# Splitting the state update of a gated recurrence into a kept and an added term, with its loop written out

## The diff under test

The state is kept as two terms, (1 - z) * h (kept) and z * hh (added), each with a high and a low f16 part, and TensorE multiplies U by each of them for R and Z: 24 matmuls a gate instead of 12. The kept term is formed on VectorE behind the reset product, its high part's products follow the H product of the same step (in program order they open the next one), and the added term's come when tanh is done. The scan is replaced by two products, two subtractions and an addition, and the f32 state is summed behind the parts. Of the three `condition0` calls, one stands ahead of the H product in steps 0 and 1 of a chunk each and one behind it in step 0; `project0` moves from steps 1 to 6 to steps 2 to 7. The loops of all three engines are written out.

```diff
--- before.py
+++ after.py
@@ -144,14 +144,15 @@
         rhh, rhl, rh32 = sb("rh_hi", [P, K * B], F16), sb("rh_lo", [P, K * B], F16), temp(K * B)
         gr, gz = sb("gr", [P, K * B]), sb("gz", [P, K * B])
 
-        fma_m, fma_ab = (temp(2 * K * B).rearrange("p (j s) -> p j s", s=2) for _ in range(2))
+        h_new, h_kept, h_added = (temp(K * B) for _ in range(3))
 
 
 
         cell_mul, cell_add, cells = (stage[:, 0, n * 4 * K * B:(n + 1) * 4 * K * B].rearrange("p (j s) -> p j s", s=4)
                                      for n in range(3))
         fg_sum, o_sum = sb("fg_sum", [P, 2 * K, B]), sb("o_sum", [P, K, B])
-        hs32, hs16 = temp(4 * K * B).rearrange("p (i j s) -> p i j s", i=2, s=2), sb("hs16", [P, K * B, 2], F16)
+        hs32, kept_parts = temp(2 * K * B).rearrange("p (i j) -> p i j", i=2), sb("kept_parts", [P, 2, K * B], F16)
+        kept_hi, kept_lo = kept_parts[:, 0, :], kept_parts[:, 1, :]
         h32 = stage[:, 1, 0:CH * K * B].rearrange("p (k n) -> p k n", k=K)
         zeros, eps, mark = sb("zeros", [P, T]), sb("eps", [P, 1]), sb("mark", [P, 8])
         tcell = sb("tcell", [P, K * B])
@@ -189,8 +190,9 @@
         r_psum, z_psum, hh_psum = sem("r_psum"), sem("z_psum"), sem("hh_psum")
         r_sig, z_sig, hh_tanh = sem("r_sig"), sem("z_sig"), sem("hh_tanh")
         rh_hi_ready, rh_32_ready, rh_lo_ready = sem("rh_hi_ready"), sem("rh_32_ready"), sem("rh_lo_ready")
-        h_hi_ready, h_32_ready, h_lo_ready = sem("h_hi_ready"), sem("h_32_ready"), sem("h_lo_ready")
-        zh_ready, x1_added = sem("zh_ready"), sem("x1_added")
+        added_hi_ready, added_32_ready, added_lo_ready = sem("added_hi_ready"), sem("added_32_ready"), sem("added_lo_ready")
+        kept_hi_ready, kept_lo_ready = sem("kept_hi_ready"), sem("kept_lo_ready")
+        h_32_ready, x1_added = sem("h_32_ready"), sem("x1_added")
 
         last_info, x0_hi_ready, x1_hi_ready = sem("last_info"), sem("x0_hi_ready"), sem("x1_hi_ready")
         x1_ready, last_psum, last_gates, last_norm, last_decay, sgc_ready, hidden_ready = (sem(n) for n in (
@@ -394,23 +396,29 @@
                 for u in range(CH):
                     t = t0 + u
                     R, Z, H = (RZH[c % 2][g][:, u] for g in range(3))
-                    h16 = hs16[:, :, 1]
-                    pe.wait_ge(h_hi_ready, t + 1)
-                    gate_products(R, U0h, U0l, h16, 0, "hi")
-                    pe.wait_ge(h_lo_ready, t + 1)
+                    pe.wait_ge(kept_hi_ready, t + 1)
+                    gate_products(R, U0h, U0l, kept_hi, 0, "hi")
+                    gate_products(Z, U0h, U0l, kept_hi, 1, "hi")
+                    pe.wait_ge(added_hi_ready, t + 1)
+                    gate_products(R, U0h, U0l, hh_, 0, "hi")
+                    pe.wait_ge(kept_lo_ready, t + 1)
+                    gate_products(R, U0h, U0l, kept_lo, 0, "lo")
+                    pe.wait_ge(added_lo_ready, t + 1)
                     gate_products(R, U0h, U0l, hl_, 0, "lo").then_inc(r_psum, 1)
-                    gate_products(Z, U0h, U0l, h16, 1, "hi")
+                    gate_products(Z, U0h, U0l, hh_, 1, "hi")
+                    gate_products(Z, U0h, U0l, kept_lo, 1, "lo")
                     gate_products(Z, U0h, U0l, hl_, 1, "lo").then_inc(z_psum, 1)
                     ahead = c < T // CH - 1
-                    if ahead and 1 <= u <= 3 * K:
-                        project0(c + 1, (u - 1) // K, (u - 1) % K)
+                    if ahead and u < 2:
+                        condition0(c + 1, 2 * u)
+                    if ahead and u >= 2:
+                        project0(c + 1, (u - 2) // K, (u - 2) % K)
                     pe.wait_ge(rh_hi_ready, t + 1)
                     gate_products(H, U0h, U0l, rhh, 2, "hi")
                     pe.wait_ge(rh_lo_ready, t + 1)
                     gate_products(H, U0h, U0l, rhl, 2, "lo").then_inc(hh_psum, 1)
-                    if ahead and u < 2:
-                        for g in ((0, 1), (2,))[u]:
-                            condition0(c + 1, g)
+                    if ahead and u == 0:
+                        condition0(c + 1, 1)
                     if c >= 1 and 1 <= u <= 3 * K:
                         if c == 1 and u == 1:
                             pe.wait_ge(stage_free, W1_PIECES)
@@ -426,10 +434,7 @@
             pe.wait_ge(u0_ready, 1)
             for c in range(2):
                 chunk0(c * CH, c)
-            with pe.Fori(PAIR, T - 2 * PAIR + 1, PAIR) as t0:
-                for c in range(2):
-                    chunk0(t0 + c * CH, 2 + c)
-            for c in range(T // CH - 2, T // CH):
+            for c in range(2, T // CH):
                 chunk0(c * CH, c)
 
             pe.wait_ge(x1_ready, 1)
@@ -602,7 +607,7 @@
                     act.wait_ge(r_psum, t + 1)
                     nc.scalar.activation(gr[:, :], R, ACT.Sigmoid, scale=UNSCALE).then_inc(r_sig, 1)
                     act.wait_ge(z_psum, t + 1)
-                    nc.scalar.activation(fma_m[:, :, 1], Z, ACT.Sigmoid, scale=UNSCALE).then_inc(z_sig, 1)
+                    nc.scalar.activation(gz[:, :], Z, ACT.Sigmoid, scale=UNSCALE).then_inc(z_sig, 1)
                     if u == 0 and c >= 1:
                         act.wait_ge(x1_added, t0)
                         x1_high(t0 - CH)
@@ -611,7 +616,7 @@
                             act.wait_ge(in_x[0], 16)
                         x0_high(t0 + 2 * CH, c)
                     act.wait_ge(hh_psum, t + 1)
-                    nc.scalar.activation(fma_ab[:, :, 0], H, ACT.Tanh, scale=UNSCALE).then_inc(hh_tanh, 1)
+                    nc.scalar.activation(h_new, H, ACT.Tanh, scale=UNSCALE).then_inc(hh_tanh, 1)
                     if c >= 1 and u >= 2:
                         if c == 1 and u == 2:
                             act.wait_ge(in_late, IN_LATE)
@@ -628,10 +633,7 @@
                 chunk0(c * CH, c)
             for i in range(1, N_LOADS):
                 act.wait_ge(in_x[i], 16)
-            with act.Fori(PAIR, T - 2 * PAIR + 1, PAIR) as t0:
-                for c in range(2):
-                    chunk0(t0 + c * CH, 2 + c)
-            for c in range(T // CH - 2, T // CH):
+            for c in range(2, T // CH):
                 chunk0(c * CH, c)
 
             act.wait_ge(x1_added, T)
@@ -712,7 +714,6 @@
             nc.vector.memset(zeros[:, :], 0.0)
             nc.vector.memset(eps[:, :], EPS)
 
-            nc.vector.memset(fma_m, 0.0)
             for t in (decay_m, decay_a, info, kept, one_first, chunk_f, chunk_one):
                 ins = nc.vector.memset(t[:, :, :], 0.0)
             then_wait(ins)
@@ -720,8 +721,10 @@
             nc.vector.memset(chunk_one[:, :, 0], 1.0)
             nc.vector.memset(suffix[:, K * B * (CH + 1):], 1.0)
             nc.vector.memset(hs32, 0.0).then_inc(h_32_ready, 1)
-            nc.vector.memset(hs16[:, :, :], 0.0).then_inc(h_hi_ready, 1)
-            nc.vector.memset(hl_, 0.0).then_inc(h_lo_ready, 1)
+            nc.vector.memset(kept_hi, 0.0).then_inc(kept_hi_ready, 1)
+            nc.vector.memset(kept_lo, 0.0).then_inc(kept_lo_ready, 1)
+            nc.vector.memset(hh_, 0.0).then_inc(added_hi_ready, 1)
+            nc.vector.memset(hl_, 0.0).then_inc(added_lo_ready, 1)
             dve.wait_ge(in_w0, 16)
             dve.wait_ge(w0_hi, 1)
             nc.vector.scalar_tensor_tensor(flat4(W0l), stage_w0, SPLIT_SCALE, flat4(W0h), ALU.mult, ALU.subtract)\
@@ -753,11 +756,6 @@
             dve.wait_ge(u0_hi, 1)
             nc.vector.scalar_tensor_tensor(flat4(U0l), stage_u0, SPLIT_SCALE, flat4(U0h), ALU.mult, ALU.subtract)\
                 .then_inc(u0_ready, 1)
-
-            def fma(out_):
-                return nc.vector.tensor_tensor_scan(out_, flat3(fma_m), flat3(fma_ab), 0.0,
-                                                    ALU.mult, ALU.add)
-
 
             def x1_lo(t):
                 return nc.vector.tensor_tensor(x1_parts[:, 1], X[:, :, bass.ds(t * B, CC)], x1_parts[:, 0], ALU.subtract)
@@ -870,37 +868,37 @@
             def chunk0(t0, c):
                 for u in range(CH):
                     t = t0 + u
-                    h, new = hs32[:, u % 2, :, 1], hs32[:, (u + 1) % 2]
+                    h, new = hs32[:, u % 2], hs32[:, (u + 1) % 2]
                     dve.wait_ge(r_sig, t + 1)
                     nc.vector.tensor_tensor(rhh[:, :], gr[:, :], h, ALU.mult).then_inc(rh_hi_ready, 1)
                     nc.vector.tensor_tensor(rh32, gr[:, :], h, ALU.mult).then_inc(rh_32_ready, 1)
                     dve.wait_ge(rh_32_ready, t + 1)
                     nc.vector.tensor_tensor(rhl[:, :], rh32, rhh[:, :], ALU.subtract).then_inc(rh_lo_ready, 1)
-
                     dve.wait_ge(z_sig, t + 1)
-                    nc.vector.scalar_tensor_tensor(fma_ab[:, :, 1], fma_m[:, :, 1], 1.0, h, ALU.subtract, ALU.mult,
-                                                   reverse0=True).then_inc(zh_ready, 1)
+                    for dst in (h_kept, kept_hi):
```

(22 more changed lines are left out.)

## The computation

```python
xz = seq @ W_z; xr = seq @ W_r; xh = seq @ W
vz = video @ C_z + b_z; vr = video @ C_r + b_r; vh = video @ C + b
def step(h, xs):
    xzt, xrt, xht = xs
    z = sigmoid(xzt + h @ U_z + vz)
    r = sigmoid(xrt + h @ U_r + vr)
    hh = tanh(xht + r * h @ U + vh)
    h_new = (1.0 - z) * h + z * hh
    return (h_new, h_new)
```

## Baseline

| what | value |
|---|---|
| median of 3 runs | 1245.21 us (1243.91 to 1245.81) |
| the profiled execution's own time | 1246.16 us |
| its span | 1244.1 us |
| mean granted TensorE clock | 0.993 |
| TensorE busy | 1109.2 us (89%), 24226 matmuls |
| VectorE busy | 1000.5 us (80%), 5063 instructions |
| ScalarE busy | 621.4 us (50%), 3070 instructions |
| instruction queues | 2.26 MB (1.88 and 0.38) |

### Its profile

How to read it: one execution, slowest core, us unless ns; L and a number is a source line. 1 busy time by engine, 2 the same in 40 slices (tenths; PEclk the granted TensorE clock), 3 DMA queues, 4 the chain that set the end, 5 groups by cost and what they waited for, 6 DMA issues and landing times.

```text
span 1244.1 us, 59127 instructions
## 1 busy us (share of the span) xinstructions
PE 1109.2 (89%) x24226; PEld 1000.5 (80%) x24226; DVE 1000.5 (80%) x5063; ACT 621.4 (50%) x3070; POOL 29.2 (2%) x44
## 2 busy tenths in 40 slices
PE   5888888898889888886479999999999999999975
PEld 5777777787778777775479888999898899999964
DVE  4688888888888888888878888878888877777788
ACT  3444444444444444444356666666666666666631
POOL 0000000000000000000000000000000000000035
PEclk9999999999999999999999999999999999999988
DMA  5100000000000000000000000000000000000002
GB/s 188 28 24 17 25 25 25 13 25 25 25 13 25 25 25 13 25 23 23 2 2 4 3 3 3 3 3 4 3 3 3 3 3 3 3 3 3 3 10 60
DMA packets 10081, 22.48 MB, mean 18 GB/s; under 512 B 1976, under 2 KB 4160, under 8 KB 9920
## 3 DMA queue, kind: packets, MB, share of 16 engines
q1 hardware_dynamic: 9920, 20.22, 5.6%
HBM read 18.12 MB, written 2.10 MB: 16 GB/s over the span
## 4 chain that ended last, share of the span: by engine, by line
PE 76%; DVE 15%; ACT 4%; issue 4%; DMA 1%; SPq 0%; DVEq 0%; ACTq 0%
PE bank L334 24%; PE bank L493 15%; PE bank L502 14%; PE bank L312 9%; PE bank L463 6%; PE bank L457 6%; DVE hs L758 4%; ACT pre L614 4%; DVE X L1165 1%; DVE pre L769 1%; DVE rh_hi L875 1%; DVE X L953 1%; PE bank L379 1%; DVE X L891 1%; DVE pre L758 1%
## 5 line engine op out<-in xcount | busy, mean ns | idle before, releaser
L502 PE MATMUL bank<-Sh,early 128*128 128x256 f16 x1136 | 234.0, 276 | 15.6 <-DVE early L1040 15.6
L493 PE MATMUL bank<-early,Sh 128*128 128x128 f16 x2272 | 236.4, 221 | 4.3 <-DVE early L983 4.3
L334 PE MATMUL bank<-hs,early 128*128 128x8 f16 x4096 | 186.8, 169 | 54.1 <-DVE hs L758 51.3
L334 PEld LDWEIGHTS bank<-hs,early 128*128 128x128 f16 x4096 | 148.9, 105 | 94.5 <-DVE hs L758 90.2
L493 PE MATMUL bank<-early,Sl 128*128 128x128 f16 x1136 | 206.8, 221 | 0.0
L493 PEld LDWEIGHTS bank<-early,Sh 128*128 128x128 f16 x2272 | 184.3, 99 | 6.5 <-DVE early L983 6.1
L683 ACT ACTIVATE early<-bank,eb1s 128x128 f32<-128x128 f32 x568 | 171.0, 357 | 33.7 <-DVE early L1040 19.1
L457 PE MATMUL bank<-h_parts,Sl 128*128 128x8 f16 x3072 | 152.3, 167 | 20.3 <-DVE h_parts L1019 19.7
L457 PEld LDWEIGHTS bank<-h_parts,Sl 128*128 128x128 f16 x3072 | 119.0, 97 | 50.9 <-DVE h_parts L1019 37.1
L502 PE MATMUL bank<-Sl,early 128*128 128x256 f16 x568 | 156.4, 275 | 0.0
L655 ACT ACTIVATE stage<-fg_sum 128x32 f32<-128x32 f32 x256 | 59.5, 233 | 164.2 <-DVE fg_sum L1003 164.0
(11 more groups left out here) (151 smaller groups left out, 2357.2 us busy)
## 6 DMA issues: line engine op xcount, KB each, us to landing
stage<-in_split SPq DMA_DIRECT2D x32, 384.0 KB, 3.2
X<-in_xT SPq DMA_DIRECT2D x4, 512.0 KB, 8.5
out<-rows_last SPq DMA_DIRECT2D x16, 128.0 KB, 2.4
pre<-in_w SPq DMA_DIRECT2D x1, 768.0 KB, 4.3
pre<-in_c SPq DMA_DIRECT2D x1, 768.0 KB, 6.7
pre<-in_u SPq DMA_DIRECT2D x1, 768.0 KB, 7.4
early<-in_eb SPq DMA_DIRECT2D x1, 640.0 KB, 3.7
stage<-in_split SPq DMA_DIRECT2D x1, 256.0 KB, 3.2
```

The costliest lines, as they stand in the source:

```text
L334: last = nc.tensor.matmul(psum[:, m, :], w[:, gate, k, m * P:(m + 1) * P], a[:, k * B:(k + 1) * B], start=False, stop=False, skip_group_ch ...
L493: last = nc.tensor.matmul(out_, w[:, m, cols], x[:, h, k, :], start=k == 0 and n == 0, stop=k == K - 1 and n == 2)
L502: last = nc.tensor.matmul(acc, part[:, t % 2, j, :], w[:, m, f * D:(f + 1) * D], start=f == 0 and n == 0, stop=False, skip_group_check=True)
```

## Timing with the edit

The edit cost 0.64% of the run time.

| what | before | after |
|---|---|---|
| median of 4 runs each | 1244.56 us (1243.79 to 1245.81) | 1252.64 us (1251.33 to 1254.39) |
| ratio, 95% interval | | 1.0064 (1.0049 to 1.0079) |
| profiled execution, span | 1246.16, 1244.1 us | 1252.64, 1250.2 us |
| first to last reset sigmoid of the first recurrence | 561.7 us | 567.7 us |
| TensorE matmuls | 24226 | 30370 |

The kernel became slower by about 8 us. The two profiled executions differ by 6.1 us of span, and the first recurrence alone by 6.0 us; the rest of the kernel did not move.

What follows compares the result with a forecast made beforehand. One latency chain was taken to bound the first recurrence, with TensorE bounding about six steps of eight. Gains of 7 us over 32 chunks, about 10 us with the loop edge, less 2 us for VectorE, gave 1237 us, range 1226 to 1254.

Steps and rivals of the forecast that it cites:

- Chain shortened by plain products in place of the scan: First recurrence, VectorE to TensorE behind tanh: 0.61 us becomes 0.53, so an unhindered step loses 0.08 us.
- a step with both projections: First recurrence: 60 small products and 12 projections need 2.16 us of TensorE against 2.11 us of latency chain; TensorE-bound.
- The sum: TensorE work of a step with both projections: 60 x 0.026 + 12 x 0.048, given as 2.16 us.
- the 0.01 that went into the forecast: Gain in us taken for each TensorE-bound step of the first recurrence, those with both projections.
- About six steps of eight are so: Per chunk of the first recurrence, about six steps are TensorE-bound and gain 0.01 us; the other two keep 0.08 us.
- 17.31 (17.53 - 0.22): Gain per chunk of the first recurrence: 6 x 0.01 + 2 x 0.08 = 0.22 us, 7 us over 32 chunks.
- Loop edge: First recurrence: unrolling removes the edge, 2.39 against 2.19 us, 14 times, 2.8 us.
- VectorE, 2 us: First recurrence: 2 us taken off the gain, for three more VectorE instructions a step and spare work starting later.
- The strongest way to a slower kernel: First recurrence, TensorE full: holds add 0.1 us on 192 steps, less 2.8 us, about 1261 us; slower at 0.23.

Runs made afterwards that it cites:

- the split kernel: The changed kernel with the hardware loops of the kernel before put back on TensorE, ScalarE and VectorE, all else as changed: 1301.71 us, ratio 1.0455.

## Afterwards

### Why the prediction was wrong

The main cause of the slowdown: with 24 more small products a step (8 columns each) TensorE's own issue takes 2.24 us, and most steps of the recurrence run at that pace, where the latency chain of the kernel before needed 2.19 us. Shown by leaving out eight of the products that TensorE works through while tanh runs, off the chain: the kernel took 1234.2 us instead of 1252.6 us. Leaving out four gave 1235.4 us. Against the kernel before with its loop written out as well, 1243.1 us, the split alone costs about 9.5 us.

- Chain shortened by plain products in place of the scan: forecast from 0.61 to 0.53 us between VectorE's instruction behind tanh and the start of TensorE's work on the low part of the state, and a step of 2.11 us. Mechanism right: with TensorE relieved the stretch took 0.55 us and most steps 2.13 to 2.15 us. In the changed kernel itself it took 0.65 us, since TensorE was not free.
- The step that failed: "a step with both projections then needs 60 x 0.026 + 12 x 0.048 = 2.16 us of TensorE". The sixty products held, 0.0267 us each: in the changed kernel twelve weight loads from the added term's first on start over 0.32 us (401.65 to 401.97). The projections (twelve matmuls of 64 columns a step) were mis-sized. Six of them and the sixteen products behind take 0.75 us between weight loads in the changed kernel with its hardware loops put back (304.52 to 305.27 us), so a projection takes (0.75 - 16 x 0.0265) / 6 = 0.054 us, not 0.048; the chain of waits gives 0.34 / 6 = 0.057 us, in the kernel before too. I had taken 0.34 us of loading less the last load's own time, but loads run ahead of the matmuls, and the group's end there is not when the next group can run: there the six loads start within 0.27 us (304.52 to 304.79), and the sixteen behind them need 0.48. Twelve projections are 0.65 to 0.68 us instead of 0.58, and the step is 2.24 us.
- The sum was also added up wrong: its terms come to 2.14 us, not 2.16, and against 2.19 us the gain of a full step would have been 0.05 us by the one and 0.03 by the other, not the 0.01 that went into the forecast. These slips brought the forecast nearer to the result, by luck. In truth a full step loses 0.05 us, and so the sign turned.
- "About six steps of eight are so": six are, the five with both projections at 2.24 us and one at 2.22 that has a gate condition in place of one of them. The two steps without the second layer's projection were to keep 0.08 us each. One of them ran at 2.14 us. The other took 2.20 us, and it took 2.20 us with eight products fewer as well, so there it is not TensorE's work that sets the time: TensorE waited for the reset product in it, which began 0.28 us after the reset sigmoid (393.38 to 393.66) instead of 0.22 (402.27 to 402.49). A chunk came to 17.77 us where 17.31 (17.53 - 0.22) was forecast.
- Loop edge (the jump back at the end of a pass), 2.8 us: right in size for the kernel before, which gained 2.1 us when its loop alone was written out. Left out of the sum were five longer steps, 2 us together. In four of them TensorE stood with nothing recorded that it waited for; that fetching the written-out code is the cause was not shown.
- VectorE, 2 us: no sign of it beyond the one step of 2.50 us. All its instructions stayed in the runs with fewer products, and those reached the chain's pace.
- The sum by the trace: the 31 chunks behind the first lose 7.2 us, about 0.23 each; less 0.4 for the first chunk (no second-layer projections, steps of about 2.14 us), plus 2 of longer steps, less 2.8 of edges, is 6.0 us, as measured between the first and the last reset sigmoid.
- The strongest way to a slower kernel had been named rightly, TensorE full, but priced as an accident, a hold that adds 0.1 us to 192 steps; it was the ordinary case, at 0.05 us a step.

The clock fell to the 1.2 GHz level in the changed kernel's profile, which invites a wrong reading. The changed kernel with its loops put back ran the same 2.24 us steps at the 2.4 GHz level, and the one run of the changed kernel that held a mean granted clock of 0.993 took 1251.3 us, beside 1252.6 to 1254.4 us at 0.744. At most a microsecond or three hang on it, and one run can't say more.

The Trainium skill, page "TensorE: Matmul & The Clock Gate", section "Wait — 56ns, not 53.3ns?", says that successive matmuls never start less than about 25 ns apart, however few columns they have; the trace agrees, 0.026 us for 8 columns. By the formula of the same section for back-to-back matmuls at the full clock, 64 columns would take about 29 ns, an estimate; here they took 0.054 us at that level, with a weight load before each, and the measurement decides.

### What to carry to other kernels

When a change buys latency with more work on an engine, first add up that engine's issue for a whole period, from starts of back-to-back groups where nothing waits, and set it beside the period; where the sum comes as near to the period as 2.16 to 2.19 us, an error of 0.07 to 0.10 us in one term decides the sign. Price small matmuls by start-to-start over several groups, not by a group's loading time less its tail; an engine that waits 0.1 us a step can still look full in a view of busy time. And where work is taken off a full engine, only the part down to the next limit pays: leaving out four products a step gained 17 us, leaving out four more 1 us.

### What the runs showed of the hardware

The loop was no detail of the change. With 36 small products a step, writing it out was worth 2.1 us (1245.2 to 1243.1); with 60, it was worth 49 us (1301.7 to 1252.6). TensorE's instruction queue goes with it: the loop of the kernel before saved fetching (1.88 MB against 3.10 written out), that of the split kernel did not (4.19 against 3.88), and TensorE stood still for 3.26 us at the edge looked at, with nothing recorded that it waited for. By count of the program a pass of the loop has 1464 TensorE instructions before (366 matmuls a chunk, two chunks, each with a weight load) and 2232 in the split. Of the 48452 TensorE instructions of the kernel before, 13 x 1464 are repeats of the pass; the other 29420, at 64 bytes each, are the 1.88 MB, so the pass was fetched once. That the size of the pass is what matters, and not that a full TensorE has no idle time to hide the jump in, was not tried by a run with passes of other sizes.

The Trainium skill, page "Runtime: NRT & Kernel Launch", section "Instruction fetch mechanics", gives TensorE room for 2048 instructions and says that a taken branch to code outside the window it holds makes the engine wait for a fetch. The bytes moved agree with the 2048 on both loops: the pass of 1464 was not fetched again, that of 2232 was.
